# Third and fourth masking of the nearness wait for the next graph's first and second weighting

## The diff under test

Ahead of the third masking of a tail, GpSimd also waits until the graph in attention has had its first weighting (k = 0); ahead of the fourth, until it has had its second (k = 1). The first and second masking, and all masking when no graph is in attention, are as they were.

```diff
+MASK_AFTER = (0, 0, 1, 2)
...
                         for t in due(at, "mask", tail):
+
+                            if att and MASK_AFTER[t]:
+                                pool.wait_ge(s_pr, att.count(EXPS, MASK_AFTER[t]))
                             pool.wait_ge(s_mask, tail.count(16, 16))
                             pool.wait_ge(s_near, tail.count(NT, t + 1))
                             pool.tensor_tensor(near[:, t, :], near[:, t, :], mask_T[:, t, :], ALU.mult
                                                ).then_inc(s_nm, 1)
```

## The program it belongs to

```python
# layer 3, attention: scores and weighting by the adjacency
scores = einsum('bhqd,bhkd->bhqk', q, k) / sqrt(16) + log(adj + 1e-06)
attn = softmax(scores, axis=-1)                  # = (adj + 1e-06) * exp(q.k - max) / sum
# layer 4, message pass
dist = sq[:, :, None] + sq[:, None, :] - 2.0 * einsum('bnd,bmd->bnm', s, s)
A = exp(-dist) * mask                            # mask is adj; A is "nearness", masked
x_nmp = einsum('bnm,bmd->bnd', A, relu(x @ w_msg.T + b_msg))
```

## Where the time went without the edit

| | before |
|---|---|
| median of 3 runs | 1270.27 us |
| profiled execution | 1268.5 us, its span 1266.7 us |
| TensorE busy | 1130.5 us, 89% |
| VectorE busy | 989.8 us, 78% |
| ScalarE busy | 838.0 us, 66% |
| GpSimd busy | 397.2 us, 31% |
| chain that ended last | VectorE 42%, TensorE 41%, issue 6%, ScalarE 5%, GpSimd 2% |
| weighting (L769, VectorE) | 256 times, 328.3 us, mean 1316 ns |
| masking (L692, GpSimd) | 64 times, 92.8 us, mean 1470 ns; 1252 / 1273 / 2255 ns least, median, most |

### Profiler output for the unedited kernel

How to read it: one execution, slowest core, us unless ns; L and a number is a source line. 1 busy time by engine, 2 the same in 40 slices (tenths; PEclk the granted TensorE clock), 3 DMA queues, 4 the chain that set the end, 5 groups by cost and what they waited for, 6 DMA issues and landing times.

```text
span 1266.7 us, 19999 instructions
## 1 busy us (share of the span) xinstructions
PE 1130.5 (89%) x6714; PEld 728.1 (57%) x6714; DVE 989.8 (78%) x2157; ACT 838.0 (66%) x1634; POOL 397.2 (31%) x455
## 2 busy tenths in 40 slices
PE   9668899998989999998989999898989999897966
PEld 8533565656465565647465565646566564745454
DVE  2468788878889888888988888888988887886831
ACT  3328577676858677686858678685857767683632
POOL 6111051424225151424315151523415142411212
PEclk9969999999999999999999999999999999998988
DMA  4120304031120304022120404022130403112100
GB/s 130 53 65 20 123 10 142 18 115 45 58 97 24 124 18 142 18 85 75 47 97 26 133 18 142 18 69 90 35 109 19 142 17 108 44 49 69 34 9 9
DMA packets 85558, 83.77 MB, mean 66 GB/s; under 512 B 11216, under 2 KB 69072, under 8 KB 85456
## 3 DMA queue, kind: packets, MB, share of 16 engines
q1 hardware_dynamic: 85456, 82.50, 20.8%
HBM read 65.42 MB, written 16.78 MB: 65 GB/s over the span
## 4 chain that ended last, share of the span: by engine, by line
DVE 42%; PE 41%; issue 6%; ACT 5%; POOL 2%; SPq 2%; DMA 1%; DVEq 0%; POOLq 0%; ACTq 0%
DVE maxes L749 15%; PE p_out L1178 7%; DVE pr L769 6%; PE p_exp L1165 5%; PE p_max L1157 4%; PE p_conv L1380 3%; DVE f_stat L732 3%; PE p_out L1380 3%; PE p_f L1252 2%; ACT f_h L964 2%; PE p_f L1149 2%; PE p_conv L1341 2%; PE p_conv L1343 2%; PE p_conv L1345 2%; PE p_max L1141 2%
## 5 line engine op out<-in xcount | busy, mean ns | idle before, releaser
L749 DVE TENSOR_REDUCE maxes<-p_max 128x1 f32<-128x512 f32 x512 | 327.2, 681 | 98.7 <-PE p_max L1157 98.4
L769 DVE SCALAR_TENSOR_TENSOR pr<-adj_T,pr 128x1024 f32<-128x1024 f32 x256 | 328.3, 1316 | 28.6 <-ACT pr L972 26.8
L972 ACT ACTIVATE pr<-p_exp 128x512 f32<-128x512 f32 x512 | 278.2, 599 | 54.0 <-PE p_exp L1165 52.0
L1157 PE MATMUL p_max<-k_st,q_st 96*128 96x512 bf16 x512 | 170.9, 395 | 54.8 <-DVE maxes L749 39.7
L1165 PE MATMUL p_exp<-q_st,k_st 98*128 98x512 bf16 x512 | 162.0, 384 | 15.0 <-ACT pr L972 12.6
L1178 PE MATMUL p_out<-pr,vals 128*32 128x512 f32 x1024 | 137.2, 607 | 3.7 <-ACT nmp_high L1110 3.1
L1157 PEld LDWEIGHTS p_max<-k_st,q_st 96*128 96x128 bf16 x512 | 43.8, 98 | 137.3 <-DVE maxes L749 92.4
L1165 PEld LDWEIGHTS p_exp<-q_st,k_st 98*128 98x128 bf16 x512 | 46.6, 97 | 131.0 <-ACT pr L972 91.0
L622 POOL TENSOR_SCALAR f_var<-f_mom 128x4 f32<-128x4 f32 x64 | 25.2, 394 | 276.6 <-DVE f_mom L736 276.6
L692 POOL TENSOR_TENSOR near<-near,mask_T 128x512 f32<-128x512 f32 x64 | 92.8, 1470 | 3.3 <-ACT near L1105 3.2
L622 POOL TENSOR_SCALAR t_var<-t_mom 128x4 f32<-128x4 f32 x16 | 3.6, 225 | 281.0 <-DVE t_mom L736 281.0
(11 more groups left out here) (221 smaller groups left out, 2437.6 us busy)
## 6 DMA issues: line engine op xcount, KB each, us to landing
adj_T<-adj_t SPq DMA_DIRECT2D x16, 1024.0 KB, 5.6
mask_T<-adj_t SPq DMA_DIRECT2D x16, 1024.0 KB, 8.1
q_st<-q_dram SPq DMA_DIRECT2D x192, 64.0 KB, 2.5
k_st<-k_dram SPq DMA_DIRECT2D x192, 64.0 KB, 2.5
q_dram<-q_part SPq DMA_DIRECT2D x48, 128.0 KB, 1.7
k_dram<-k_part SPq DMA_DIRECT2D x48, 128.0 KB, 1.7
x_in<-x SPq DMA_DIRECT2D x16, 256.0 KB, 3.1
out<-x SPq DMA_DIRECT2D x16, 256.0 KB, 3.2
```

Source lines behind the costliest of these rows:

```text
L749: dve.tensor_reduce(maxes[:, h, 2 * half + b:2 * half + b + 1], p_max[:, b, :], AX.X, ALU.max).then_inc(s_mx, 1)
L769: dve.scalar_tensor_tensor(out=pr[:, r, :, :], in0=adj_T[:, att.par, t, :].unsqueeze(1).to_broadcast([P, 2, N]), scalar=ADJ_EPS, in1=pr[:, ...
L972: act.activation(pr[:, k % RING, b, :], p_exp[:, b, :], ACT.Exp).then_inc(s_e, 1)
L1157: pe.matmul(p_max[:, b, :], q_st[0:SCORE_ROWS, att.par, h, qb * P:qb * P + P], k_st[0:SCORE_ROWS, att.par, h, :], start=True, stop=True).t ...
```

## Measured

Run time went down by 1.6%.

| | before | after |
|---|---|---|
| median | 1270.35 us (1269.18 to 1271.1, 4 runs) | 1248.49 us (1247.82 to 1251.56, 4 runs) |
| ratio | | 0.9837, 95% interval 0.9825 to 0.985 |
| span of the profiled execution | 1266.7 us | 1248.8 us |
| granted clock, mean | 0.975 | 0.973 |
| weightings, 256 | 328.3 us | 307.0 us |

The kernel is 21.9 us faster. Nothing but the two waits was added. The weightings lost 328.3 - 307.0 = 21.3 us of their time, where the chain that ended last runs through VectorE.

What follows compares the result with a forecast made beforehand. The prediction took the chain of waits to run through VectorE where the change acts. It took 0.8 us per graph, 15 x 0.8 = 12 us, 1270.3 - 12 = 1258 us, with 8 chances in 10 for 1251 to 1266 us.

Steps and rivals of the forecast that it cites:

- VectorE bounds the stretch, and the two weightings are what shrinks: VectorE, without a gap from 529 to 540 us: first weighting gains 1.1 us, second 0.5 us, once the maskings wait.
- The waits cost nothing, as the readers on TensorE come three microseconds later: GpSimd: delayed maskings end near 531.7 and 534.2 us, their TensorE readers come at about 537.8 and 538.9 us.
- Fifteen graphs: Graphs with a graph ahead of them in attention, each taken to gain 0.8 us: 15 x 0.8 = 12 us.
- Not all arrives: ScalarE: softplus follows the fifth pair of exponentials, so moves up by its 0.80 us idle only; 0.8 us per graph.
- The third masking and the weighting slow each other by about 1 us: GpSimd and VectorE, kernel before: weighting 2.29 us against median 1.22, two maskings 3.48 us against 2.5 undisturbed.

## Looking back

### Why the prediction was wrong in size

The main cause of the measured 21.9 us: in the kernel before, GpSimd started the third masking 0.06 us ahead of VectorE's first weighting, and VectorE was held until that masking had ended, which cost it 1.07 us in each of fourteen rounds; the pair-low subtraction (a small GpSimd operation behind the maskings) cost the second weighting another 0.57 us in the same way. VectorE was the bound in that stretch. With both holds gone a round takes 70.50 us in place of 71.94, and fourteen rounds are 20.2 of the 21.9 us. With the wait of the third masking alone the kernel ran at 0.9837 of before, as with both waits; with those two maskings cut to one column, and no wait, at 0.9835.

- **VectorE bounds the stretch, and the two weightings are what shrinks.** Right: the prediction had 1.1 and 0.5 us, the trace has 1.07 and 0.47.
- **The waits cost nothing, as the readers on TensorE come three microseconds later.** Right in the fourteen rounds: the maskings end at 524.0 and 526.4 us in the trace after, ahead of the message product of 526.48 to 530.5 us, and cutting those maskings to one column gained no more than the waits. Not in the last round: there the maskings used to end before the first weighting began, and with the waits TensorE stood 0.65 us for the fourth.
- **Fifteen graphs.** One too many: in the last round with a graph in attention nothing collided, so fourteen rounds gained. This made the forecast larger, not smaller.
- **"Not all arrives": the softplus can move up by ScalarE's 0.80 us of idle "and no more, as it follows the fifth pair of exponentials"; 0.8 us per graph.** This is the step that failed, and it put the forecast at 1258 us where 1248.49 was measured, below the range of 1251 to 1266. The fifth pair was taken as fixed. It was itself late because of VectorE: TensorE waited for maxima that came after the slow weighting. In the timeline of before, TensorE and ScalarE:

```profile
532.08 0.39 PE L1157 MATMUL p_max<-k_st,q_st 96*128 96x512 bf16 x1
532.68 0.39 PE L1157 MATMUL p_max<-k_st,q_st 96*128 96x512 bf16 x1 [0.21 <-DVE maxes L749]
532.90 0.60 PE L1165 MATMUL p_exp<-q_st,k_st 98*128 98x512 bf16 x2
...
534.71 1.08 ACT L972 ACTIVATE pr<-p_exp 128x512 f32<-128x512 f32 x2 [0.24 <-PE p_exp L1165]
```

  After, the two score products that form the maxima run as one piece, with no wait for VectorE:

```profile
524.20 0.60 PE L1162 MATMUL p_max<-k_st,q_st 96*128 96x512 bf16 x2
524.64 0.60 PE L1170 MATMUL p_exp<-q_st,k_st 98*128 98x512 bf16 x2
```

  The fifth pair starts 5.03 us after the first weighting instead of 5.58. So the softplus gained 0.55 + 0.80 us, and 0.11 from starting on the heels of the exponentials: 1.46 us. The forecast of 0.8 us per graph was the term that was too small; 1.44 us was measured. With TensorE held back at that place by five transposes, which put the fifth pair 0.55 us back to where it was, and the weightings still fast, the kernel gave back 8.3 us and the round was 71.05 us: 0.9 us of gain per round, close to the 0.8 that was forecast with TensorE unmoved.
- **"The third masking and the weighting slow each other by about 1 us."** Wrong as a mechanism, without effect on the sum: the masking that came first took its normal 1.26 us and the weighting 2.30 us, as the kernel showed in which only the fourth masking waits. The second microsecond that GpSimd lost was the fourth masking's, held by the weighting in its turn. It matters for the design: with the third wait alone the fourth masking starts second, GpSimd pays (2.25 us), VectorE doesn't (1.31 us, as with both waits), the pair-low subtraction falls behind the second weighting too, and the fourth wait is not needed.

The Trainium skill, "SBUF — State Buffer", section "Who interferes with whom", says that a VectorE instruction with two inputs in SBUF contends with a GpSimd instruction that reads SBUF. The Trainium skill, "SBUF — State Buffer", section "SBUF: two separate sides", says that whichever of the two starts first gets the shared pair of ports for the whole instruction while the other fully blocks. The rows agree: 1.26 against 2.30 us with GpSimd first, 1.31 against 2.25 us with VectorE first, and 1.76 us when the masking ahead was cut in half. The Trainium skill, "SBUF — State Buffer", section "Who interferes with whom", also says that issue order decides who blocks; in the kernel before, a lead of 0.06 us for GpSimd cost VectorE 1.07 us per round.

### What to carry to other kernels

When an instruction of VectorE with two SBUF inputs shows well above its line's median, look at what GpSimd started just ahead of it; a wait that makes GpSimd come second moves the cost to the engine with time to spare, and one wait at the head of the group may be enough. When you ask how much of a saved microsecond arrives, take no neighbour's start as fixed: follow each engine that the stretch meets back to see whether its own lateness hangs on the operation that you shorten. A trace row that joins several instructions hides which of them was the long one; open the window between them. And count the rounds in which the collision really stands in the trace: a wait that helps in fourteen rounds can cost in one where nothing collided.

### What the runs showed of the hardware that was not expected

- The hold is by whole instruction and does not depend on the held one's size: of two maskings of 128x1 beside a weighting of 1.22 us, the one ahead took 0.19 us and the one behind 1.18.
- A held weighting ended 1.09 us after the instruction that held it: 530.77 + 1.26 = 532.03 and 530.82 + 2.30 = 533.12 us with the third masking free, 527.92 + 0.72 = 528.64 and 527.97 + 1.76 = 529.73 us with that masking in halves. By itself it takes 1.22 us, so an estimated 0.13 us of it (1.22 - 1.09) is not held up.
- Maxima over scores in PSUM (VectorE, no input in SBUF) took 1.27 to 1.28 us for two beside full maskings, and 1.28 us at 538.75 us in the trace of before, where GpSimd was idle.
- Which engine pays turned on a lead of 0.05 to 0.2 us: GpSimd ahead by 0.05 us made the weighting 2.30 us; VectorE ahead by 0.2 us made it 1.31 us. That is 0.1 us over its median; it had started 0.2 us before the third masking ended.
